# Expert stage of an attention and mixture-of-experts kernel: 256-row tiles, first- and second-layer products in turn, a one-pass product

## The chip, the cores and the metric

One NeuronCore of a Trainium2 chip runs the whole program. TensorE (PE in the profile; its weight loads are PEld) multiplies, VectorE (DVE), ScalarE (ACT) and GpSimd (POOL) do elementwise work, SyncE (SP) issues most transfers. The metric is the device time of one execution in microseconds (us).

## What is computed

The reference adds a banded attention to the residual stream, then a mixture of experts with the two best of eight. The expert part sets the stage that is changed:

```python
x = x + attention(layernorm(x))            # x: 16 x 512 x 256
n = layernorm(x)                           # 8192 tokens of 256
gating = softmax(n @ Wg + bg)              # 8 experts
top_k_indices = argsort(gating)[..., -2:]
h1 = n @ W1[e] + b1[e]; h3 = n @ W3[e] + b3[e]      # 256 -> 512
h = silu(h1 * h3)
expert_outputs = h @ W2[e] + b2[e]                  # 512 -> 256
mixed = sum(topk_w * topk_out)
x = x + mixed @ Wf + bf
```

The kernel folds Wf into W2 beforehand. Each token goes to two experts, so the experts handle 16384 rows in all.

## The kernel before

**Attention stage** (`build_attention`). A loop over 16 batches of 512 tokens. For each batch DVE chooses the two experts of each token, and POOL (`place`, `scatter`) computes each row's place in its expert's region of the DRAM scratch `routed` and writes the rows there: four indirect DMAs (L712, one for 128 tokens) for the first choice and, later in the step, four for the second. A row of `routed` is 520 16-bit words: the normalised token in a high and a low half (256 float16 each) and 8 words of meta data, which are token number, both gates, and which expert was first. `expert_tables` (DVE) then writes for each expert the number of tiles, the number of tiles before it and where the region ends; `fill` writes 512 neutral rows there. POOL ends the stage by waiting for all scatters. `expert_scales` (DVE) makes the powers of two by which products are unscaled.

**Expert stage** (`build_experts`). Each engine runs the same loop nest: experts 0 to 7, and for each a hardware loop over its tiles of `FT` = 512 rows (`NB` = 4 blocks of 128). `g` counts tiles over all experts. Every product is made of three float16 products (high by high, high by low, low by high). Per tile:

- SP (L1427): loads `tile_rows` (520 KB) once PE has transposed the tile before. With the first tile of an expert it also issues the fill and the 2 x 768 KB of weights of the next expert (L165, L1421).
- PE: `hidden` (L1468) for m = 0 to 3: 12 products of 512 columns each into `p_h`, which has two buffers; then `result` (L1479) for m = 0 to 3: 12 products of 256 columns each into `p_y`. Between result 1 and result 2 it transposes the next tile (L1453, 16 transposes into `p_t`). So within a tile all hidden products come before all result products.
- ACT, for each m: first factor t1 out of `p_h` with scale and bias (L1517), silu hf (L1522), high half of h (L1526); then the high half of the next tile's columns xt (L1508, 2 instructions) and yw = y x gate (L1532, 4 instructions).
- DVE, for each m: second factor t3 with scale and bias (L1573), a drain, product t1 x t3 (L1577), low half of h (L1566, `split`); then the low half of xt (L1542), the gate words picked from the row's meta data (L1547 to L1559), and y out of `p_y` (L1587, 2 instructions).
- POOL, for each of 4 blocks: a tiny instruction that carries the wait for yw (L85, "tick") and an indirect DMA that adds 128 rows of yw into `out` (L1599).

A token may appear in the tiles of two experts, so the additions of one tile must have landed before those of the next start: ACT waits on `s_sc` before it writes yw, which has one buffer. xt, h, y, `p_y` and `tile_rows` have one buffer as well.

Of the kernel before, what the change touches and what calls it, by code (L numbers as in the profile page):

```python
# [5 lines left out]
F32 = mybir.dt.float32  # L6
# [9 lines left out]
P = 128  # L16
# [15 lines left out]
FT = 512  # L32
NB = FT // P
KC = HID // P
TOKENS = B * S
REGION = TOKENS + FT
META = 8

M_TOKEN, M_GATES, M_FIRST = 0, 2, 6
# [39 lines left out]
def wait_on_tick(nc, pool, tick, column, sem, value):  # L79


    if isinstance(value, int) and value <= 0:
        return
    pool.wait_ge(sem, value)
    nc.gpsimd.tensor_tensor(tick[:, column:column + 1], tick[:, NB:NB + 1], tick[:, NB:NB + 1], ALU.add)  # L85

# [72 lines left out]
T_COUNT, T_FIRST, T_FILL = range(3)  # L159


def fill(nc, sp, io, kept, e, s_fill):

    at = sp.value_load(kept["table"][0:1, T_FILL, e:e + 1], min_val=e * REGION, max_val=e * REGION + TOKENS)
    sp.dma_start(io["routed"][bass.ds(at, FT), :].rearrange("(p b) r -> p b r", p=P), kept["fill_rows"][:]).then_inc(s_fill, 16)  # L165


def build_setup(nc, io, keep):

    with ExitStack() as ctx:  # L170
# [80 lines left out]
        def _(pool):  # L251
# [5 lines left out]
            nc.gpsimd.memset(keep["tick"][:], 0.0)  # L257
# [211 lines left out]
def build_attention(nc, io, keep):  # L469
    with ExitStack() as ctx:  # L470
# [188 lines left out]
        def _(pool):  # L659
# [16 lines left out]
            def place(b):  # L676
# [3 lines left out]
                gate_words = words[:, :, M_GATES:M_GATES + 4].bitcast(F32)  # L680
# [3 lines left out]
                nc.gpsimd.tensor_copy(gate_words[:, :, 0], gw[0][:])  # L684
                nc.gpsimd.tensor_copy(gate_words[:, :, 1], gw[1][:])
                nc.gpsimd.tensor_copy(words[:, :, M_FIRST:M_FIRST + 2].bitcast(F32)[:, :, 0], first[0][:])
# [22 lines left out]
            def scatter(b, j):  # L709

                for t in range(NT):
# [211 lines left out]
        def _(dve):  # L923
# [146 lines left out]
            def expert_tables():  # L1070
# [11 lines left out]
                nc.vector.tensor_scalar(cnt_f[:], cnt_i[:], 1.0, None, ALU.max)  # L1082
                dve.drain()
                nc.vector.tensor_copy(table[:, T_COUNT, :], cnt_f[:])
                for e in range(NE):
                    nc.vector.tensor_tensor(first_f[:, e + 1:e + 2], first_f[:, e:e + 1], cnt_f[:, e:e + 1], ALU.add)
                    dve.drain()
                nc.vector.tensor_copy(table[:, T_FIRST, :], first_f[:, 0:NE]).then_inc(s_tab, 1)

            def expert_scales():  # L1090
# [19 lines left out]
                nc.vector.tensor_scalar(keep["h_scale"][:], keep["h_scale"][:], W_TOP, None, ALU.mult)  # L1110

# [223 lines left out]
def build_kept(nc, ctx):  # L1335
    def sb(name, shape, dt=F32):
# [3 lines left out]
            "runs": sb("runs", [P, NT + 1, NE]), "expert_row": sb("expert_row", [P, NE]), "tick": sb("tick", [P, NB + 1])}  # L1340
# [32 lines left out]
def build_experts(nc, io, kept):  # L1373
    with ExitStack() as ctx:
# [10 lines left out]
        tile_rows = sb("tile_rows", [P, NB, ROW], U16)  # L1385
        meta_next = sb("meta_next", [P, NB, META], U16)
        meta = sb("meta", [P, NB, META], U16)
        gate = sb("gate", [P, NB])
        gate_2 = sb("gate_2", [P, NB])
        xt = [sb(f"xt_{n}", [P, NC, FT], F16) for n in ("hi", "lo")]  # L1390
        t1 = [sb(f"t1_{p}", [P, FT]) for p in range(2)]
        t3 = [sb(f"t3_{p}", [P, FT]) for p in range(2)]
        hf = [sb(f"hf_{p}", [P, FT]) for p in range(2)]
# [3 lines left out]
        p_h = pb("p_h", [P, 2, 2, FT])  # L1397
        p_y = pb("p_y", [P, 2, 2, D])
        p_t = pb("p_t", [P, 2, NC, FT], F16)

        s_w = [sem(f"s_w{e}") for e in range(NE)]
        s_fill, s_rows, s_t, s_tc, s_meta = sem("s_fill"), sem("s_rows"), sem("s_t"), sem("s_tc"), sem("s_meta")
        s_h, s_t1, s_t3, s_p, s_silu, s_hi, s_lo = (sem(n) for n in ("s_h13", "s_t1", "s_t3", "s_prod", "s_silu", "s_hhi", "s_hlo"))
        s_y, s_yb, s_yw, s_sc = sem("s_y"), sem("s_yb"), sem("s_yw"), sem("s_ysc")
        s_next = sem("s_next")
        block = ctx.enter_context(nc.Block())
        MAX_TILES = TOKENS // FT

        def tiles(eng, body):

            for e in range(NE):
                count = eng.value_load(kept["table"][0:1, T_COUNT, e:e + 1], min_val=1, max_val=MAX_TILES)
                first = eng.value_load(kept["table"][0:1, T_FIRST, e:e + 1], min_val=e, max_val=e * MAX_TILES)
                with eng.Fori(0, count) as j:
                    body(e, j, first + j)

        @block.sync
        def _(sp):
# [4 lines left out]
            def load(e, j, g):  # L1423

                sp.wait_ge(s_t, g)
                sp.wait_ge(s_next, g)
                sp.dma_start(tile_rows[:], io["routed"][bass.ds(e * REGION + j * FT, FT), :].rearrange("(b p) r -> p b r", p=P)).then_inc(s_rows, 16)  # L1427

            for e in range(NE):
                if e:  # L1430
                    sp.wait_ge(s_fill, 16 * e)
                count = sp.value_load(kept["table"][0:1, T_COUNT, e:e + 1], min_val=1, max_val=MAX_TILES)
                first = sp.value_load(kept["table"][0:1, T_FIRST, e:e + 1], min_val=e, max_val=e * MAX_TILES)
                load(e, 0, first)
# [3 lines left out]
                with sp.Fori(1, count) as j:  # L1438
                    load(e, j, first + j)
            last = sp.value_load(kept["table"][0:1, T_FIRST, NE - 1:NE], min_val=NE - 1, max_val=NE * MAX_TILES)  # L1440
            count = sp.value_load(kept["table"][0:1, T_COUNT, NE - 1:NE], min_val=1, max_val=MAX_TILES)
            load(0, 0, last + count)

        @block.tensor
        def _(pe):
            def transposes(g):

                pe.wait_ge(s_rows, 16 * g + 16)
                pe.wait_ge(s_tc, 4 * g)
# [7 lines left out]
            transposes(0)  # L1457

            def hidden(e, g, m):
# [212 lines left out]
```

## Time and profile before

| | us |
|---|---|
| median of 3 runs | 1624.34 (1618.4 to 1628.37) |
| profiled execution, its own time | 1636.08 |
| its span, first to last instruction | 1634.3 |
| attention stage (until the first tile load is issued) | 998.35 |
| expert stage, from there to the end | 635.95 |

The span is the time between the first and the last instruction on the core. An engine's busy time is the sum of its instructions; a wait is put down to what released it. "Chain that ended last" is followed back from the last instruction of the kernel, at each step to whatever let it start. The granted clock is TensorE's, 1.00 being 2.4 GHz and 0.50 being 1.2 GHz.

### The profile page before, as it was taken

How to read it: one execution, taken by the hardware profiler on the slowest of the kernel's cores; microseconds unless marked ns; L12 is line 12 of the kernel's file. 1: busy time of each engine (PE TensorE's matmuls, PEld its weight loads, DVE VectorE, ACT ScalarE, POOL GpSimd, SP SyncE). 2: the span in 40 equal slices, each digit the busy share in tenths (PEclk: the TensorE clock that was granted, in tenths of full speed). 3: DMA queues.
4: the chain of work that ended last, by engine and by line, in shares of the span. 5: the costliest groups of instructions: out<-in, count | busy, mean ns of one | idle time of the engine just before them, and what ended most of it. 6: DMA issues, size and time to landing. Idle time of an engine off the chain costs nothing. (4 is left out here: it accounts for less than half of the span.)

```text
span 1634.3 us, 44444 instructions
## 1 busy us (share of the span) xinstructions
PE 1391.7 (85%) x17368; PEld 846.5 (52%) x17368; DVE 1009.0 (62%) x2063; ACT 915.7 (56%) x1403; POOL 745.2 (46%) x977
## 2 busy tenths in 40 slices
PE   6668888888878889888887624999999999999997
PEld 5534454445544455444554422556565656666664
DVE  4235677685676856667566442667676767676765
ACT  1345667554665555645444302786666666666665
POOL 2022226445574454744436552343545444444545
PEclk9877998988988888888766656999999999999999
DMA  6375354534555354453532313353534443443333
GB/s 141 133 171 132 90 165 118 168 100 142 143 149 159 100 149 132 129 137 101 144 104 73 100 39 131 65 108 54 118 98 71 110 114 54 90 83 66 53 66 45
DMA packets 148767, 177.40 MB, mean 109 GB/s; under 512 B 37489, under 2 KB 120945, under 8 KB 148609
## 3 DMA queue, kind: packets, MB, share of 16 engines
q1 hardware_dynamic: 107968, 118.77, 26.4%
q0 software_dynamic: 27456, 33.85, 12.0%
q10 hardware_dynamic: 13184, 22.56, 4.5%
q8 instruction: 112, 1.84, 0.5%
q14 instruction: 47, 0.38, 0.1%
HBM read 86.41 MB, written 91.05 MB: 109 GB/s over the span
## 5 line engine op out<-in xcount | busy, mean ns | idle before, releaser
L988 DVE TENSOR_REDUCE mx<-p_max 128x4 f32<-128x736 f32 (+1 forms) x256 | 219.3, 857 | 240.6 <-PE p_max L1228 204.0
L814 ACT ACTIVATE probs<-p_exp,unscale 128x736 f32<-128x736 f32 (+1 forms) x256 | 210.4, 822 | 211.5 <-PE p_exp L1228 158.0
L1599 POOL DMA_INDIRECT out<-yw,meta x148 | 239.7, 1620 | 37.4 <-issue 37.4
L85 POOL TENSOR_TENSOR tick<-tick 128x1 f32<-128x1 f32 x148 | 100.7, 680 | 318.8 <-ACT yw L1532 318.8
L1517 ACT ACTIVATE t<-p_h,b,undo 128x512 f32<-128x512 f32 x148 | 115.0, 777 | 99.8 <-PE p_h L1468 97.4
L1573 DVE TENSOR_SCALAR t<-p_h,undo,b 128x512 f32<-128x512 f32 x148 | 119.4, 807 | 81.4 <-PE p_h L1468 81.4
L1259 PE MATMUL p_out<-probs,v 64*32 64x184 f32 (+1 forms) x4096 | 159.3, 357 | 8.3 <-issue 6.0
L674 POOL TENSOR_TENSOR qk_lo<-qf,qk_hi 128x512 f16<-128x512 f32 x64 | 83.9, 1311 | 168.6 <-ACT qk_hi L798 168.3
L1566 DVE SCALAR_TENSOR_TENSOR h_lo<-hf,h_scale,h_hi 128x512 f16<-128x512 f32 x148 | 111.1, 751 | 71.0 <-ACT h_hi L1526 71.0
L1221 PE MATMUL p_max<-mask,ident_bf 64*64 64x368 bf16 (+1 forms) x1024 | 93.8, 356 | 67.3 <-DVE mx L988 60.3
L1468 PE MATMUL p_h<-xt_hi,w_hi 128*128 128x512 f16 x496 | 147.5, 379 | 0.9 <-issue 0.4
L1468 PE MATMUL p_h<-xt_hi,w_lo 128*128 128x512 f16 x496 | 147.5, 379 | 0.0
L1468 PE MATMUL p_h<-xt_lo,w_hi 128*128 128x512 f16 x496 | 147.5, 379 | 0.0
L712 POOL DMA_INDIRECT routed<-rows,slots x128 | 128.3, 1002 | 36.4 <-issue 36.4
L1479 PE MATMUL p_y<-w_lo,h_hi 128*128 128x256 f16 x496 | 135.2, 273 | 0.0
L1479 PE MATMUL p_y<-w_hi,h_lo 128*128 128x256 f16 x496 | 135.2, 273 | 0.0
L1479 PE MATMUL p_y<-w_hi,h_hi 128*128 128x256 f16 x496 | 135.2, 273 | 0.0
L1221 PE MATMUL p_exp<-mask,ident_bf 64*64 64x368 bf16 (+1 forms) x1024 | 93.0, 345 | 39.2 <-ACT probs L814 33.9
L1577 DVE TENSOR_TENSOR t<-t 128x512 f32<-128x512 f32 x148 | 102.5, 692 | 20.0 <-ACT t L1517 6.2
L1526 ACT ACTIVATE h_hi<-hf,h_scale 128x512 f16<-128x512 f32 x148 | 106.8, 722 | 12.1
L1532 ACT ACTIVATE yw<-y,gate 128x256 f32<-128x256 f32 x148 | 63.1, 496 | 81.9 <-DVE y L1587 81.9
L796 ACT ACTIVATE qf<-p_sh,qk_bias,unscale 128x512 f32<-128x512 f32 x64 | 49.8, 777 | 103.6 <-PE p_sh L1196 91.5
(251 smaller groups left out, 2991.0 us busy)
## 6 DMA issues: line engine op xcount, KB each, us to landing
tile_rows<-routed SPq DMA_DIRECT2D x38, 520.0 KB
qk_dram<-qk_hi SPq DMA_DIRECT2D x128, 128.0 KB
qs<-qk_dram SPq DMA_DIRECT2D x64, 192.0 KB, 4.4
ks<-qk_dram SPq DMA_DIRECT2D x64, 192.0 KB, 5.3
x_in<-in_x SPq DMA_DIRECT2D x16, 512.0 KB, 4.5
qk_dram<-qk_lo SPq DMA_DIRECT2D x64, 128.0 KB
w_mat<-in_W ACTq DMA_DIRECT2D x16, 512.0 KB, 5.3
out<-x_sb SPq DMA_DIRECT2D x16, 512.0 KB
```

The lines of the kernel that those rows point to most:

```text
L712: nc.gpsimd.indirect_dma_start(out=io["routed"], out_offset=bass.IndirectOffsetOnAxis(ap=slots[b % 3][:, j, t:t + 1], axis=0), in_=rows[b ...
L814: nc.scalar.activation(probs[r % 3][:, :, 0:hi - lo].rearrange("p (e s) w -> p e s w", e=2), p_exp[:, :, 0:2 * WIN].rearrange("p e (s w) - ...
L988: nc.vector.tensor_reduce(out=maxes, in_=p_max[:, :, 0:2 * WIN].rearrange("p e (s w) -> p e s w", s=2)[:, :, :, 0:hi - lo], axis=AX.X, op= ...
L1221: nc.tensor.matmul(out, keep["ident_bf"][Q * e:Q * e + Q, Q * e:Q * e + Q], keep["mask"][Q * e:Q * e + Q, None, off:off + hi - lo].to_broa ...
L1259: last = nc.tensor.matmul(p_out[32 * g:32 * g + 32, half, lo:hi], v[b % 3][rows_of, k, 4 * gk + g, :], probs[r % 3][rows_of, g, 0:hi - lo] ...
L1468: last = nc.tensor.matmul(p_h[:, m % 2, k, :], w[e][a][:, k, HID * c + P * m:HID * c + P * m + P], xt[x][:, c, :], start=(n == 0 and c == ...
L1479: last = nc.tensor.matmul(p_y[:, b // 2, b % 2, :], h[a][:, m, P * b:P * b + P], w[e][v][:, 2, D * m:D * m + D], start=(m == 0 and n == 0 ...
L1517: nc.scalar.activation(t1[m % 2][:], p_h[:, m % 2, 0, :], ACT.Identity, bias=kept["b13"][:, 0, e, m:m + 1], scale=kept["undo13"][:, 0, e:e ...
L1526: nc.scalar.activation(h[0][:, k, :], hf[k % 2][:], ACT.Copy, scale=kept["h_scale"][:, e:e + 1]).then_inc(s_hi, 1)
L1566: nc.vector.scalar_tensor_tensor(h[1][:, k, :], hf[k % 2][:], kept["h_scale"][:, e:e + 1], h[0][:, k, :], ALU.mult, ALU.subtract).then_inc ...
L1573: nc.vector.tensor_scalar(t3[m % 2][:], p_h[:, m % 2, 1, :], kept["undo13"][:, 1, e:e + 1], kept["b13"][:, 1, e, m:m + 1], ALU.mult, ALU.a ...
L1599: nc.gpsimd.indirect_dma_start(out=io["out"].rearrange("b s d -> (b s) d"), out_offset=bass.IndirectOffsetOnAxis(ap=meta[:, b, M_TOKEN:M_T ...
```

## The change

- **Tile size.** `FT` is 256 (`NB` = 2). The fill stays at 512 rows (`FILL`), and an expert has at least two tiles (`MIN_TILES`). The number of tiles of an expert is its rows divided by `FT`, rounded up.
- **Order on PE.** The stage is pipelined by one tile. In the body of tile g PE runs hidden(0) and hidden(1) of g, result(0) of the tile before (`p`), the transposes of tile g + 1, hidden(2) and hidden(3) of g, and result(1) to result(3) of `p`. The first body has no result part; four results follow after the last body. The first tile of each expert is written out as straight code, since its `p` belongs to the expert before, and the others run in a hardware loop.
- **p_h** has four buffers of [2, 256] (one for each m), `p_y` is [2, 256].
- **One-pass product.** DVE computes (p_h + b3') x t1 in one instruction for each m (L1573 and L1577 become one). Both unscaling factors are put into ACT's first factor (`undo`), and `expert_scales` rescales b1 and b3 to fit.
- **Wider ACT and DVE steps.** silu, high half and split work on two m at once (512 columns), as does y on the whole tile; xt is copied by one ACT and one DVE instruction. In ACT's order: factors 0, 1, issue of the words load, factor 2, `high_columns` of the next tile, factor 3, silu and high half for q = 0 and 1, then yw of the tile before.
- **Meta data.** A row has 6 words of it: token, gate, second gate. The gate that counts is written into the row itself: before the second group of scatters of a batch POOL waits for the first group to have landed, copies the second gate over the first, and drains. The experts load only the first 512 words of a row with the tile; ACT issues a separate small DMA (`load_words`, 256 x 8 bytes) for token and gate.
- **POOL** copies the token numbers into a tile of its own before each scatter (in place of the tick), and drains. ACT's words load waits until both token columns of the tile before are copied. The landing of each block's scatter has a semaphore of its own (`s_sc[b]`).

The diff, cut to its core:

```diff
-FT = 512
+FT = 256
 NB = FT // P
+MIN_TILES = 2
+FILL = MIN_TILES * FT
...
-META = 8
-M_TOKEN, M_GATES, M_FIRST = 0, 2, 6
+META = 6
+M_TOKEN, M_GATE, M_SECOND = 0, 2, 4
+USED = 4
...
             def scatter(b, j):
+                if j:
+                    words = rows[b % 3][:, :, 2 * D:ROW]
+                    pool.wait_ge(s_scat[b % 3], 128 * (b // 3) + 64)
+                    nc.gpsimd.tensor_copy(words[:, :, M_GATE:M_GATE + 2].bitcast(F32)[:, :, 0],
+                                          words[:, :, M_SECOND:M_SECOND + 2].bitcast(F32)[:, :, 0])
+                    pool.drain()
...
         def tiles(eng, body):
             for e in range(NE):
+                body(e, load_last(eng, e - 1) if e else None, e - 1)
+                count, first = load_count(eng, e), load_first(eng, e)
+                with eng.Fori(0, count - 1) as j:
+                    body(e, first + j, e)
...
+            def load(at, g):
+                after(sp, s_t, g)
+                sp.dma_start(tile_rows[:], io["routed"][bass.ds(at, FT), 0:2 * D].rearrange("(b p) r -> p b r", p=P)).then_inc(s_rows, 16)
...
+            def hidden(e, p, m):
                 if m == 0:
-                    pe.wait_ge(s_tc, 4 * g + 4)
+                    pe.wait_ge(s_tc, XT_PARTS if p is None else XT_PARTS * p + 2 * XT_PARTS)
+                if m % 2 == 0 and p is not None:
+                    pe.wait_ge(s_p, KC * p + m + 2)
...
             def result(e, g, m):
                 if m == 0:
-                    pe.wait_ge(s_yb, 2 * g)
-                pe.wait_ge(s_lo, 4 * g + (m + 1))
+                    after(pe, s_y, g)
+                if m % 2 == 0:
+                    pe.wait_ge(s_lo, 2 * g + m // 2 + 1)
...
+            def body(e, p, before):
+                if e and before != e:
+                    pe.wait_ge(s_w[e], 32)
+                hidden(e, p, 0)
+                hidden(e, p, 1)
+                if p is not None:
+                    result(before, p, 0)
+                transposes(1 if p is None else p + 2)
+                hidden(e, p, 2)
+                hidden(e, p, 3)
+                if p is not None:
+                    for m in range(1, KC):
+                        result(before, p, m)
...
+            def high_columns(g):
                 act.wait_ge(s_t, g + 1)
+                after(act, s_h, KC * g)
+                nc.scalar.activation(xt[:, 0], p_t[:, 0, 0:NC], ACT.Copy).then_inc(s_tc, 1)
+            def first_factor(e, g, m):
+                act.wait_ge(s_h, KC * g + m + 1)
+                nc.scalar.activation(t1[m][:], p_h[:, m, 0, :], ACT.Identity, bias=kept["b13"][:, 0, e, m:m + 1],
+                                     scale=kept["undo"][:, e:e + 1]).then_inc(s_t1, 1)
+            def silu(e, g, p, q):
+                act.wait_ge(s_p, KC * g + 2 * q + 2)
+                nc.scalar.activation(hf[q][:], t3[q][:], ACT.Silu)
+                act.drain()
+                if p is not None:
+                    act.wait_ge(s_r, 2 * p + q + 1)
+                nc.scalar.activation(h[0][:, 2 * q:2 * q + 2, :], hf[q][:], ACT.Copy, scale=kept["h_scale"][:, e:e + 1]).then_inc(s_hi, 1)
+            def load_words(at, g):
+                after(act, s_tok, NB * g)
+                act.dma_start(words[:], io["routed"][bass.ds(at, FT), 2 * D:2 * D + USED].rearrange("(b p) r -> p b r", p=P)).then_inc(s_words, 16)
+            def weighted(g):
+                act.wait_ge(s_words, 16 * g + 16)
+                act.wait_ge(s_y, g + 1)
                 for b in range(NB):
+                    after(act, s_sc[b], 16 * g)
+                    nc.scalar.activation(yw[:, b, :], y[:, b, :], ACT.Copy,
+                                         scale=words[:, b, M_GATE:M_GATE + 2].bitcast(F32)).then_inc(s_yw, 1)
...
+            def body(e, p, at):
+                g = 0 if p is None else p + 1
+                first_factor(e, g, 0)
+                first_factor(e, g, 1)
+                if p is not None:
+                    load_words(at, p)
+                first_factor(e, g, 2)
+                high_columns(g + 1)
+                first_factor(e, g, 3)
+                silu(e, g, p, 0)
+                silu(e, g, p, 1)
+                if p is not None:
+                    weighted(p)
...
+            def product(e, g, m):
+                dve.wait_ge(s_t1, KC * g + m + 1)
+                nc.vector.scalar_tensor_tensor(t3[m // 2][:, m % 2, :], p_h[:, m, 1, :], kept["b13"][:, 1, e, m:m + 1], t1[m][:],
+                                               ALU.add, ALU.mult).then_inc(s_p, 1)
...
+            def body(e, p, before):
+                g = 0 if p is None else p + 1
+                for m in range(KC - 1):
+                    product(e, g, m)
+                copy_columns(g + 1)
+                product(e, g, KC - 1)
+                split(e, g, 0)
+                if p is not None:
+                    take_result(before, p)
+                split(e, g, 1)
...
+            def body(g):
                 for b in range(NB):
+                    if b == 0:
+                        after(pool, s_sc[NB - 1], 16 * g)
+                    pool.wait_ge(s_yw, NB * g + (b + 1))
+                    nc.gpsimd.tensor_tensor(tokens[:, b:b + 1], words[:, b, M_TOKEN:M_TOKEN + 2].bitcast(I32),
+                                            nought[:], ALU.add).then_inc(s_tok, 1)
+                    pool.drain()
                     nc.gpsimd.indirect_dma_start(out=io["out"].rearrange("b s d -> (b s) d"), out_offset=bass.IndirectOffsetOnAxis(
+                        ap=tokens[:, b:b + 1], axis=0), in_=yw[:, b, :], in_offset=None,
+                        bounds_check=TOKENS - 1, oob_is_err=False, compute_op=ALU.add).then_inc(s_sc[b], 16)
```

## Rows read from the trace of the kernel before

**Rows 1.** Busy time by stretch: us of each engine, then PEclk, DMA share, GB/s.

```profile
1108.00:1600.00 492.00, 491.03 (x3308) 303.70 (x3309) 343.35 (x626) 321.70 (x534) 231.60 (x240) 1.00 0.41 81
```

**Rows 2.** Chain that ended last, two tiles: start us, us, what.

```profile
1209.39 10.52 PE p_h L1468 x48
1219.91 2.62 PE p_y L1479 x24
1223.42 2.62 PE p_y L1479 x24
1226.04 10.36 PE p_h L1468 x48
```

**Rows 3.** Groups by line, expert stage: x count, busy us, mean ns, idle before.

```profile
L1517 ACT ACTIVATE t<-p_h,b,undo 128x512 f32<-128x512 f32 x148 | 115.0, 777 | 99.8 <-PE p_h L1468 97.4
L1566 DVE SCALAR_TENSOR_TENSOR h_lo<-hf,h_scale,h_hi 128x512 f16<-128x512 f32 x148 | 111.1, 751 | 71.0 <-ACT h_hi L1526 71.0
L1526 ACT ACTIVATE h_hi<-hf,h_scale 128x512 f16<-128x512 f32 x148 | 106.8, 722 | 12.1
...
L1532 ACT ACTIVATE yw<-y,gate 128x256 f32<-128x256 f32 x148 | 63.1, 496 | 81.9 <-DVE y L1587 81.9
...
L1587 DVE SCALAR_TENSOR_TENSOR y<-p_y,undo,b_rows 128x512 f32<-128x512 f32 x74 | 52.1, 746 | 8.5 <-PE p_y L1479 8.5
...
L1508 ACT ACTIVATE xt_hi<-p_t 128x512 f16<-128x512 f16 x76 | 41.1, 592 | 46.3 <-PE p_t L1453 46.3
```

**Rows 4.** Line L839, ACT's DMA issue: duration ns min/median/max, then its landing.

```profile
L839 ACTq DMA_DIRECT2D w_mat<-in_W x16: 390/390/395, 125.3 to 819.1; - x16
...
DMA to landing us min/median/max: 3.6/5.3/9.2
```

**Rows 5.** Timeline, 1202 to 1217: start us, us, engine, line, instruction.

```profile
1202.58 0.59 PE L1468 MATMUL p_h<-xt_hi,w_lo 128*128 128x512 f16 x2
...
1203.22 0.78 ACT L1517 ACTIVATE t<-p_h,b,undo 128x512 f32<-128x512 f32 x1 [0.49 <-PE p_h L1468]
...
1203.89 0.62 ACT L1522 ACTIVATE hf<-t 128x512 f32<-128x512 f32 x1
...
1204.59 0.72 ACT L1526 ACTIVATE h_hi<-hf,h_scale 128x512 f16<-128x512 f32 x1
...
1213.39 1.82 POOL L1599 DMA_INDIRECT out<-yw,meta  x1 [0.16 <-issue]
...
1216.62 1.06 POOL L85 TENSOR_TENSOR tick<-tick 128x1 f32<-128x1 f32 x1
```

**Rows 6.** Timeline of ACT at the end of the kernel.

```profile
1623.69 1.70 ACT L1532 ACTIVATE yw<-y,gate 128x256 f32<-128x256 f32 x4 [2.16 <-DVE y L1587]
```

**Rows 7.** Timeline of POOL at the end of the kernel.

```profile
1624.28 0.18 POOL L85 TENSOR_TENSOR tick<-tick 128x1 f32<-128x1 f32 x1 [7.73 <-ACT yw L1532]
1625.00 1.55 POOL L1599 DMA_INDIRECT out<-yw,meta  x1 [0.54 <-issue]
1626.03 0.75 POOL L85 TENSOR_TENSOR tick<-tick 128x1 f32<-128x1 f32 x1
...
1630.82 1.55 POOL L1599 DMA_INDIRECT out<-yw,meta  x1 [0.16 <-issue]
```

**Rows 8.** Chain that ended last, start of the expert stage.

```profile
998.35 3.70 DMA tile_rows<-routed
1002.09 1.90 PE p_t L1453 x16
```

**Rows 9.** DMA issues by line: count, KB each, median us to landing.

```profile
w_lo<-w_split SPq DMA_DIRECT2D x7, 768.0 KB, 8.6
```

**Rows 10.** Timeline of POOL at the end of the attention stage.

```profile
959.06 1.11 POOL L712 DMA_INDIRECT routed<-rows,slots  x1 [0.82 <-issue]
...
993.20 0.96 POOL L712 DMA_INDIRECT routed<-rows,slots  x1 [0.30 <-issue]
```

**Rows 11.** Groups of ACT by line, expert 0's tiles, 1024 to 1108.

```profile
L1522 ACT ACT_TABLE_LOAD x5 | 6.4, 1283 | 0.1
```

More of the change, by code:

```diff
@@ L76, in wait, with after @@
     eng.wait_ge(sem, value)
-def wait_on_tick(nc, pool, tick, column, sem, value):
+def after(eng, sem, value):
     if isinstance(value, int) and value <= 0:
         return
-    pool.wait_ge(sem, value)
-    nc.gpsimd.tensor_tensor(tick[:, column:column + 1], tick[:, NB:NB + 1], tick[:, NB:NB + 1], ALU.add)
+    eng.wait_ge(sem, value)
 LEAD_BATCHES = 2
@@ L1437, in _ @@
                     weights(e + 1)
[L1438 to L1442, printed above, removed]
+                count, first = load_count(sp, e), load_first(sp, e)
+                with sp.Fori(0, count - 1) as j:
+                    load(e * REGION + FT + j * FT, first + j + 1)
+            last_tile = load_last(sp, NE - 1)
+            load(0, last_tile + 1)
         @block.tensor
@@ L1481, in result @@
                                                 skip_group_check=True)
[L1482 to L1499 removed]
+                if m % 2:
+                    last.then_inc(s_r, 1)
@@ L1501, in _ @@
+            transposes(0)
+            last_tile = tiles(pe, body)
+            for m in range(KC):
+                result(NE - 1, last_tile, m)
         @block.scalar
         def _(act):
-            def copy_parts(g):
+            def high_columns(g):
                 act.wait_ge(s_t, g + 1)
-                act.wait_ge(s_h, 4 * g)
-                for c in range(NC):
-                    nc.scalar.activation(xt[0][:, c, :], p_t[:, 0, c, :], ACT.Copy).then_inc(s_tc, 1)
-            copy_parts(0)
@@ L1536, in _, with copy_columns @@
+            for e in range(NE):
+                body(e, load_last(act, e - 1) if e else None, at)
+                count, first = load_count(act, e), load_first(act, e)
+                with act.Fori(0, count - 1) as j:
+                    body(e, first + j, e * REGION + j * FT)
+                at = e * REGION + count * FT - FT
+            last_tile = load_last(act, NE - 1)
+            load_words(at, last_tile)
+            weighted(last_tile)
         @block.vector
         def _(dve):
-            def copy_parts(g):
+            def copy_columns(g):
@@ L1592, in _ @@
+            copy_columns(0)
+            take_result(NE - 1, tiles(dve, body))
         @block.gpsimd
         def _(pool):
[L1594 to L1596 removed]
+            def body(g):
                 for b in range(NB):
[L1598 to L1601 removed]
@@ L1609, in build_routing_kept @@
+            with pool.Fori(1, last_tile + 1) as g:
+                body(g)
+            for b in range(NB):
+                pool.wait_ge(s_sc[b], 16 * last_tile + 16)
 def build_routing_kept(nc, ctx, keep):
```

198 lines of the change are left out of this document (63 added, 135 removed).

## The prediction

> **What bounds the kernel now.** I read the page's busy shares first, then busy time by stretch, to see whether the expert stage has one limit or several. In its body, 1108 to 1600 us, PE is busy 491.03 of 492.00 us at a granted clock of 1.00, which is the 2.4 GHz level; ACT has 321.70 and POOL 231.60 [rows 1]. The chain that ended last confirms it: it is nothing but p_h, p_y, p_t, and p_h again, with no wait between. So TensorE's stream is the limit, and only three things can win time: fewer columns, less at the head and the tail, or the stalls of single stretches.
>
> Prices come from the same chain [rows 2]. 48 products of 512 columns take 10.36 us, 215.8 ns each; 24 of 256 columns take 2.62 us, 109.2 ns each; the 16 transposes between 1222.53 (1219.91 + 2.62) and 1223.42 take 0.89 us, 55.6 ns each. A 512-row tile is 10.36 + 2 x 2.62 + 0.89 = 16.49 us, and the run of rows repeats so.
>
> **Fewer rows.** Routing the reference's own inputs by its own rule gives 2810, 1338, 1049, 2780, 706, 2752, 2637 and 2312 rows for the eight experts. In 512-row tiles that is 6+3+3+6+2+6+6+5 = 37 tiles (the trace has 148 yw instructions, four a tile: 37, [rows 3]). In 256-row tiles it is 11+6+5+11+3+11+11+10 = 68. PE's work per new tile is 48 hidden products and 24 result products, now all of 256 columns with a weight load each, as the p_y ones have today, and 8 transposes: 72 x 109.2 + 8 x 55.6 = 7.86 + 0.45 = 8.31 us. 37 x 16.49 = 610.1; 68 x 8.31 = 565.1. This is the gain, 45 us, if the other engines let PE run.
>
> The Trainium skill ("TensorE: Matmul & The Clock Gate", Back-to-back issue gap) says that in a real stream with weight loads N=128 runs at about 81 ns and N=512 at about 131 ns, so that small N is dearer by column; between them 256 would be near 98 ns, and 96 hidden products would take 9.4 us where 48 took 6.3, a loss. The trace disagrees: 215.8 and 109.2 ns [rows 2].
>
> **Does a tile fit in 8.31 us on the others?** ACT per instruction: t 777, h_hi 722, yw 496, xt_hi 592 ns [rows 3], hf 0.62 us [rows 5]; yw (256 wide) against h_hi (512 wide, same form) gives 0.88 ns a column, so a first factor of 256 is 777 - 226 = about 550 ns. Four of these, one xt_hi, two hf, two h_hi, two yw and a DMA issue of 0.39 [rows 4]: 2.20 + 0.59 + 1.23 + 1.44 + 0.99 + 0.39 = 6.9 us. DVE: four products of about 0.5 (half to all of the 0.75 of a 512-wide one, not shown in the trace; it decides nothing), a copy of about 0.4, two splits of 0.75 and one y of 0.75: 4.7 us [rows 3]. Both fit; what matters is the order. Count from the end of hidden(3)'s slot; PE needs 1.97 (18 products) for result 1 to 3, then 2.62 for the next hidden(0) and (1).
>
> Loop one, PE-ACT-DVE. ACT starts 0.21 after the slot's end (last pair 1202.58, slot end 1203.01, t at 1203.22); start to start, t to hf is 0.67, hf to h_hi 0.70 [rows 5]; the first of these is t's length less 0.11, and h_hi to the next hf is likewise taken as 0.63. high_columns 0.21, last factor 0.70, hf 1.15, h_hi 1.85 to 2.57, split to 3.3, take_result to 4.05. result(p, 0), which waits for it, is due at 4.59: 0.5 us spare. xt is ready at 0.85, due at 1.97.
>
> Loop two, ACT-POOL-ACT, is new: load_words on ACT waits until POOL has copied both token columns of the tile before. The second h_hi ends at 3.90, yw follows y at 4.1. From yw's start [rows 6] to the second tick's end (1626.78, [rows 7]) is 3.09 us: yw, tick, 0.54 gap, a scatter of 1.55, tick. So the tokens are copied at 7.2, the DMA is issued until 7.8, the third factor runs until 8.3, and high_columns is due at 8.52. Spare 0.2 here, 0.7 with loop one's slack behind it. Value loads sit ahead of the first factor, where ACT has 1.2 us of waiting anyway. Behind the waiting load_words stand ACT's third factor and the next tile's columns, so PE waits when this chain is late by more than 0.7. The words themselves are issued at 7.8 and wanted at 8.31 + 4.1: 4.6 us. Their landing isn't shown; nearest rows: a 520 KB tile 3.70 [rows 8], w_mat 3.6 at best and 9.2 at worst [rows 4]. I take 3.7, hidden. The scatters' landing (at most 1634.3 - 1632.37 = 1.9 us for the last, [rows 7]) is over at about 11; the next yw(1) is at 12.8. So I take no stall in the steady state.
>
> **Expert changes.** A change costs PE 10.52 - 10.36 = 0.16 now [rows 2] with two value loads; then three loads, at about 15 places: 15 x 0.3 = 4.5 us. After each first tile SP queues the fill and 1.5 MB of weights, whose last part needs 8.6 us [rows 9]; one words load and one scatter fall into each burst. If these land as late as 9.2, PE loses 9.2 - 4.6 - 0.7 = 3.9; if as early as 3.7, nothing. I take 1 us, 7 times: 7.
>
> **The head.** POOL ends the attention stage alone: last scatter 993.20 to 994.16, with 0.30 between two [rows 10]. The last batch's second group now waits until the first has landed, then copies the gates and drains. Landing is between 1.9 (above) and 4.2 (994.16 to the next stage's first load at 998.35, [rows 8]); with 2.5, the copy 0.2, and the gap after a drain of 0.82 for the usual 0.30 [rows 10] it is 3.2, and for the batch before 1.0: together 4 us, uncovered (3 to 6). In earlier batches POOL idles for ACT and this is hidden, as are DVE's extra scale and table lines behind the scatters.
>
> First load at 1002.4, landed 3.0 later (3.70 for twice the bytes), 8 transposes at the 1.2 GHz level 0.95 (16 took 1.90, [rows 8]), one copy 0.6: first product at 1007.1. Two hidden rounds at that level 5.2: 1012.3. The second rows are queued behind fill and weights: w_lo's 8.6 from 1004.8 puts them at 1014.0. Transposes, hidden(2) and (3): 1017.1, and 0.85 for the columns, which nothing covers in this body: 1017.9.
>
> **Sum.** 67 bodies x 8.31 = 556.8: 1574.7. Changes 4.5, bursts 7: 1586.2. hidden(3) of the last tile ends 1.97 before, 1584.2. Tail from there: splits 4.7, results 0 and 1 from 4.08 to 5.39, 2 and 3 to 6.7, take 6.9 to 7.65, yw, first scatter at 9.0, second 10.95 to 12.5, landed 14.4: 1598.6. Against the span of 1634.3 (execution 1636.08) that is 35.7 less. Included is that expert 0 loses its two table loads a tile, 1.28 us each in its present loop [rows 11], since the loop is now entered with silu's table. The three runs' median, 1624.34, is 11.7 below the profiled time; I take the saving off it: 1588.6.
>
> **Rivals.** (A) Loop two is longer than its slack. A drain's gap of 0.82 instead of 0.54, a scatter of 1.82 for 1.55 and a tick of 1.06 for 0.75 [rows 5] add 0.28 + 0.27 + 0.31 = 0.9 to the 7.8 us loop: 8.7 a tile, 0.39 x 68 = 27 us, 1616: no change. For: loops are balanced within 0.2 us. Against: these rarely meet.
> (B) Slower: the words' landing. A cycle runs issue, landing, yw, scatter, tokens, next issue: landing + 3.4. It sets the tile from a landing of 4.9; 5.7 makes 9.1 a tile, 0.8 x 68 = 54, and the kernel 1.1% slower, 1643. For: w_mat's median is 5.3. Against: that is 512 KB behind other loads, and words are 2 KB on ACT's own queue.
> (C) 256-column products don't hide their weight load in the hidden part, as the page above has it: each 10 ns on 72 x 68 products cost 49 us, 1638. p_y's 24 in 2.62 speak against it.
> (D) Bursts and changes cost nothing: 1577, inside the forecast's range.
>
> **Chances.** Forecast with (D) 0.75 (own range 1568 to 1608), (A) 0.12, (B) 0.07, (C) 0.03, slower in another way 0.03. The range reaches over most of (A): 1566 to 1616. Faster by over 1% (under 1608) 0.77, within 1% 0.11, slower by over 1% 0.12; 1% is about what a measurement of this kernel can tell from no change, the three runs spanning 10 us.
>
> **What would show it.** Right: 68 tiles, period 8.3, p_h 109 ns apart, PE without idle time in the body, no wait of p_y on y, no table loads in expert 0, the expert stage starting some 4 us later. Wrong: PE idle before p_y or p_h of over 0.3 a tile, traced to ACT's third factor behind the token copy (A) or to yw behind the words (B); product spacing over 112 (C); attention longer by more than 6.

## The result: slower, and where the time went

| | before | changed |
|---|---|---|
| median of 10 runs each, us | 1621.45 (1615.74 to 1628.37) | 1712.19 (1699.52 to 1720.91) |
| ratio to before | | 1.055, 95% interval 1.052 to 1.059 |
| span of the profiled execution, us | 1634.3 | 1710.5 |

The forecast was 1588.6 us, a gain of 2.2%. The kernel became 5.5% slower. Busy time of the changed kernel in the body of its expert stage (us, then PE, PEld, DVE, ACT, POOL with counts, PEclk, DMA share, GB/s):

```profile
1100.00:1690.00 590.00, 506.87 (x4591) 428.82 (x4588) 251.90 (x463) 344.03 (x638) 205.47 (x233) 0.96 0.38 68
```

Against [rows 1] PE is no longer the limit: it is busy in 506.87 of 590 us, where it was 491.03 of 492. No other engine is near full either; ACT is at 58% and POOL at 35%. So the stage is held by a chain of waits, not by any engine's work. The waits of the changed kernel from 1020 to 1690 us (who waited for whom, us in total, times, longest):

```profile
DVE t L1596 <- ACT t L1539: 312.1, 133, 7.1
POOL out L1634 <- issue: 282.3, 132, 8.0
POOL tokens L1631 <- DMA out<-yw,tokens: 149.7, 62, 3.1
ACT t L1539 <- POOL tokens L1631: 125.7, 58, 2.4
PEld p_h L1491 <- DVE t L1596: 96.9, 55, 6.3
ACT yw L1559 <- DMA out<-yw,tokens: 89.0, 62, 4.7
```

Read it from PE upwards: PE (L1491) waits for DVE's product, DVE for ACT's factor, ACT for POOL's token copy, POOL for the landing of its own scatter. And between copy and scatter POOL stands for 282 us in "issue", that is, for nothing that this view can name. The POOL timeline of the changed kernel shows where it stands, and that this repeats (start us, us, line, instruction, idle before):

```profile
1307.97 1.55 POOL L1634 DMA_INDIRECT out<-yw,tokens  x1 [0.93 <-issue]
1309.00 0.74 POOL L1631 TENSOR_TENSOR tokens<-words,nought 128x1 int32<-128x1 int32 x1
1312.65 1.55 POOL L1634 DMA_INDIRECT out<-yw,tokens  x1 [2.90 <-issue]
1316.55 0.18 POOL L1631 TENSOR_TENSOR tokens<-words,nought 128x1 int32<-128x1 int32 x1 [2.34 <-DMA out<-yw,tokens]
1317.66 1.55 POOL L1634 DMA_INDIRECT out<-yw,tokens  x1 [0.93 <-issue]
1318.69 0.75 POOL L1631 TENSOR_TENSOR tokens<-words,nought 128x1 int32<-128x1 int32 x1
1326.61 1.55 POOL L1634 DMA_INDIRECT out<-yw,tokens  x1 [7.17 <-issue]
```

The first scatter of a tile starts at 1307.97, the second at 1312.65, the next tile's first at 1317.66: this tile takes 4.68 + 5.01 = 9.69 us (the median of all 67 steps from tile to tile is 9.75). Before, two scatters were 1.94 us apart in [rows 7], with a gap of 0.16. Now the gap in front of the second is 2.90 us, and 7.17 where a burst of weights is on the way. Nothing stands there but POOL's `drain`, put there so that the token copy is done before the scatter reads it. The same place in the chain that ended last (start us, us, what), and the scatter's landing by line (source L1634):

```profile
1309.52 0.22 POOL tokens L1631
1309.75 2.15 issue
1311.89 0.03 POOLq L1634
...
1312.65 3.72 DMA out<-yw,tokens
...
1319.21 0.22 POOL tokens L1631
1319.43 6.42 issue
```

```profile
DMA to landing us min/median/max: 2.7/3.8/8.9
```

The chain calls the stretch "issue", but the drain has a record of its own, which shows when one asks for its line (L1633; duration in ns, min/median/max):

```profile
L1633 POOLq DRAIN  x136: 303/1857/9066, 1020.8 to 1703.0; - x136
```

The first scatter starts at 1307.97; with the median of 3.8 us it has landed at 1311.8, and the drain lets go at 1311.89. For the scatter started at 1317.66, inside a burst, the DMA issues of the stretch 1319.2 to 1322.9 give a landing of 8.1, so at 1325.8, and the drain lets go at 1325.85. Taken one by one from the same trace, all 68 drains that stand behind the first scatter of a tile end 0.07 to 0.09 us after that scatter's landing, while the landings range from 3.1 to 8.9 us.

Why the landing is late in a burst shows in the DMA rows of 1319.2 to 1322.9. The first two tell what moved in that stretch, the last is the issue:

```profile
DMA packets 245, 1.18 MB, mean 319 GB/s; under 512 B 32, under 2 KB 32, under 8 KB 245
...
q1 hardware_dynamic: 245, 1.18, 96.1%
...
out<-yw,tokens POOLq DMA_INDIRECT x1, 8.1
```

No packet of the scatter's queue (q0) is there in 3.7 us, only SP's fill and weights (q1). In the quiet tile the scatter's packets begin about 2 us after its start; here more than 5 us pass. The Trainium skill ("DMA: Bandwidth & Descriptors", Queues, rings and completion order) says that a DMA engine takes turns between queues only at the ends of packets of some 9 to 17 descriptors. The 3.7 us without q0 fit that, but no run here counts descriptors.

That gives theory T: **a drain of POOL also waits until the indirect DMA ahead of it has landed.** The two scatters of a tile then run one after the other, landing included, and since the next tile's first token copy waits for the second's landing anyway, a tile costs two full round trips: 3.8 + 0.9 us from the first scatter to the second, 3.8 + 1.3 us from there to the next tile's first, 9.8 us in all. Rivals: (F) a drain behind a scatter costs a fixed 2.9 us; (A) the loop over token copy, words load and ACT's third factor sets the tile by itself.

### The profile page after: what moved, and what is told of

It reads as the page before. It is cut to its first block and busy times, and to the rows that moved or that the text cites. A ratio compares the mean times of both kernels' runs of the same rounds, so it can differ in the third digit from the quotient of the medians.

```text
span 1710.5 us, 47748 instructions
## 1 busy us (share of the span) xinstructions
PE 1364.5 (80%) x18656; PEld 966.6 (57%) x18656; DVE 887.4 (52%) x1833; ACT 905.1 (53%) x1473; POOL 700.7 (41%) x953
## 5 line engine op out<-in xcount | busy, mean ns | idle before, releaser
L1491 PE MATMUL p_h<-xt_parts,w_hi 128*128 128x256 f16 x1824 | 283.9, 280 | 74.7 <-DVE xt_parts L1592 74.7
L1634 POOL DMA_INDIRECT out<-yw,tokens x136 | 211.8, 1557 | 289.2 <-issue 289.2
L1596 DVE SCALAR_TENSOR_TENSOR t<-p_h,b,t 128x256 f32<-128x256 f32 x272 | 129.6, 483 | 334.3 <-ACT t L1539 322.7
L1491 PEld LDWEIGHTS p_h<-xt_parts,w_hi 128*128 128x128 f16 x1824 | 176.1, 100 | 110.5 <-DVE t L1596 87.9
L1539 ACT ACTIVATE t<-p_h,b,undo 128x256 f32<-128x256 f32 x272 | 145.5, 559 | 158.8 <-POOL tokens L1631 125.7
L1491 PE MATMUL p_h<-xt_parts,w_lo 128*128 128x256 f16 x912 | 179.2, 279 | 0.0
L1631 POOL TENSOR_TENSOR tokens<-words,nought 128x1 int32<-128x1 int32 x136 | 62.9, 463 | 186.6 <-DMA out<-yw,tokens 154.4
L1559 ACT ACTIVATE yw<-y,words 128x256 f32<-128x256 f32 x136 | 68.6, 507 | 119.4 <-DMA out<-yw,tokens 93.5
L1503 PE MATMUL p_y<-w_hi,h_lo 128*128 128x256 f16 x456 | 125.8, 276 | 0.0
L1235 PEld LDWEIGHTS p_max<-mask,ident_bf 64*64 64x64 bf16 x1024 | 30.2, 106 | 150.7 <-DVE mx L992 83.6
```

Source lines behind the costliest of these rows:

```text
L1235: nc.tensor.matmul(out, keep["ident_bf"][Q * e:Q * e + Q, Q * e:Q * e + Q], keep["mask"][Q * e:Q * e + Q, None, off:off + hi - lo].to_broa ...
L1491: last = nc.tensor.matmul(p_h[:, m, k, :], w[e][a][:, k, HID * c + P * m:HID * c + P * m + P], xt[:, x, c, :], start=(n == 0 and c == 0), ...
L1503: last = nc.tensor.matmul(p_y[:, b, :], h[a][:, m, P * b:P * b + P], w[e][v][:, 2, D * m:D * m + D], start=(m == 0 and n == 0 and b == 0), ...
L1539: nc.scalar.activation(t1[m][:], p_h[:, m, 0, :], ACT.Identity, bias=kept["b13"][:, 0, e, m:m + 1], scale=kept["undo"][:, e:e + 1]).then_i ...
L1596: nc.vector.scalar_tensor_tensor(t3[m // 2][:, m % 2, :], p_h[:, m, 1, :], kept["b13"][:, 1, e, m:m + 1], t1[m][:], ALU.add, ALU.mult).the ...
L1634: nc.gpsimd.indirect_dma_start(out=io["out"].rearrange("b s d -> (b s) d"), out_offset=bass.IndirectOffsetOnAxis(ap=tokens[:, b:b + 1], ax ...
```

## The experiments

Each kernel's profile is one execution, and the attention stage alone ends up to 13 us earlier or later from one execution to the next. The experts' part is therefore read from the traces, from the issue of the first tile load to the end of the span (us). The kernels behind "two drains", "explicit wait", "no weights" and the two variants of the kernel before were timed once each.

| kernel | first tile load | end | expert stage |
|---|---|---|---|
| before | 998.35 | 1634.3 | 636.0 |
| changed | 993.62 | 1710.5 | 716.9 |
| one drain a tile | 997.68 and 996.21 | 1594.4 and 1592.4 | 596.7 and 596.2 |
| two drains in place of each | 996.79 | 1721.8 | 725.0 |
| one drain, explicit wait | 993.06 | 1737.9 | 744.8 |
| changed, no weights | 1002.73 | 1688.4 | 685.7 |
| before, with drains | 989.71 | 1809.0 | 819.3 |
| before, 256 rows | 1001.00 | 1717.1 | 716.1 |
| one drain, bursts split | 994.25 and 1001.26 | 1582.6 and 1589.6 | 588.4 and 588.3 |

### One drain a tile instead of two

```diff
                 for b in range(NB):
                     if b == 0:
                         after(pool, s_sc[NB - 1], 16 * g)
-                    pool.wait_ge(s_yw, NB * g + (b + 1))
-                    nc.gpsimd.tensor_tensor(tokens[:, b:b + 1], words[:, b, ...], nought[:], ALU.add).then_inc(s_tok, 1)
-                    pool.drain()
+                        pool.wait_ge(s_yw, NB * g + 1)
+                        nc.gpsimd.tensor_tensor(tokens[:], words[:, :, ...][:, :, 0], nought[:], ALU.add).then_inc(s_tok, 1)
+                        pool.drain()
+                    else:
+                        pool.wait_ge(s_yw, NB * g + (b + 1))
+                        nc.gpsimd.tensor_tensor(tick[:, 0:1], tick[:, 1:2], tick[:, 1:2], ALU.add)
```

ACT's words load waits for one token copy a tile accordingly, and for its own last yw.

> The changed kernel, but POOL copies both token columns in one instruction before the first scatter of a tile and drains once; before the second scatter stands the tiny tick of the kernel before instead of copy and drain. Theory T (a drain of POOL waits until the indirect DMA before it has landed, so that the two scatters of a tile run one after the other, landing included; in the changed kernel 2 x (3.77 landing + 1.1) = 9.74 us a tile): the second scatter starts about 1.94 us after the first, the loop of POOL falls to about 3.8 + 1.1 + 1.9 = 6.9 us, PE sets the tile again at about 8.3 to 8.5, and 68 tiles give 1712 - 68 x 1.3 = about 1620 us, or less where the bursts of weights no longer hold the drain. Rival F (the drain costs a fixed 2.9 us behind a scatter, whatever has landed): the same for this kernel, but the waits of 7 us at expert changes stay in some other place. Rival A (the loop from token copy over the words load and ACT's third factor sets the tile): a period above 9 us stays, 1680 or more.

Measured: 1590.65 us, 0.978 of the kernel before (0.973 to 0.983). Repeated in five rounds:

> The kernel of e1 once more, in more rounds, on the same chip as e9 so that the two can be compared: again about 1590 us, 0.978 of the kernel before.

1591.55 us, 0.978 again (0.974 to 0.983). POOL's timeline and busy time by stretch in the first of these two:

```profile
1316.04 1.56 POOL L1639 DMA_INDIRECT out<-yw,tokens  x1 [1.03 <-issue]
...
1317.99 1.56 POOL L1639 DMA_INDIRECT out<-yw,tokens  x1 [0.16 <-issue]
```

```profile
1100.00:1560.00 460.00, 455.63 (x4374) 408.36 (x4372) 242.53 (x439) 324.35 (x602) 194.33 (x221) 1.00 0.47 84
```

The scatters are 1.95 us apart, PE is busy for 455.63 of 460 us at the 2.4 GHz level, and 120 us are gone from the expert stage. The 1620 us of the expectation were too high since they took off only the steady tiles' share; with the second drain gone, the bursts hold POOL for less too.

This run alone doesn't part T from F, and it doesn't rule out (A) either, since the edit shortens (A)'s loop as well: the words load now waits for a copy ahead of both scatters. The changed kernel's own trace rules (A) out. There ACT has written the tile's first yw at 1315.35, and POOL takes it up only at 1316.55, when the scatter before has landed, as the POOL timeline above shows. (A)'s loop had 1.2 us to spare.

```profile
1314.84 0.51 ACT L1559 ACTIVATE yw<-y,words 128x256 f32<-128x256 f32 x1 [0.16 <-DVE y L1607]
```

### A second drain, and an explicit wait

```diff
                     pool.drain()
+                    pool.drain()
```

> The changed kernel with two drains in place of each one before a scatter. Theory T: the second drain finds nothing outstanding and costs only what a drain costs on its own (the gap of 0.93 us before the first scatter has one drain and nothing in flight; at most that much more): two a tile, so at most 68 x 1.9 = 126 us and as little as 68 x 0.3 = 20 us more than 1712. Rival F (a fixed 2.9 us for each drain that has a scatter before it): the gap before the second scatter grows from 2.9 to about 5.8 us, and the tile by 2.9 + 0.9: 1712 + 68 x 3.8 = 1970.

Measured: 1723.57 us. POOL's timeline in that kernel:

```profile
1314.80 1.55 POOL L1635 DMA_INDIRECT out<-yw,tokens  x1 [1.01 <-issue]
...
1319.55 1.55 POOL L1635 DMA_INDIRECT out<-yw,tokens  x1 [2.97 <-issue]
```

And the added drain's own record (its line, L1634, in ns):

```profile
L1634 POOLq DRAIN  x136: 41/41/41, 1023.5 to 1717.7; - x136
```

The gap with nothing in flight grows from 0.93 to 1.01, the one behind a scatter from 2.90 to 2.97: a drain that finds nothing to wait for costs 0.08 us. F would have wanted 5.8 in place of 2.97, so F falls. The 11 us more (8 us in the expert stage) are less than the 20 that the expectation gave as the least. The other way round, the drain is left out and POOL waits for the landing by its semaphore (in the kernel with one drain a tile):

```diff
                         pool.wait_ge(s_yw, NB * g + (b + 1))
+                        pool.wait_ge(s_sc[0], 16 * g + 16)
```

> The kernel of e1 (one drain a tile), with an explicit wait: before the second scatter POOL also waits until the first scatter's own semaphore says that it has landed. No drain is there. Theory T (the second drain of the changed kernel did nothing but this): landing 3.77 us, tick 0.18, gap 0.54, so the second scatter starts about 4.5 us after the first and the loop is 3.8 + 1.2 + 4.5 = 9.5 us a tile: 1590 + 68 x 1.2 + some 25 at the weight bursts = about 1695. Rival (the drain costs by itself, landing is earlier than that): a scatter spacing well under 4 us and a time near 1590 to 1620.

Measured: 1739.73 us. The second scatter starts 4.55 us after the first, as T expects:

```profile
1307.45 1.56 POOL L1640 DMA_INDIRECT out<-yw,tokens  x1 [1.05 <-ACT yw L1561]
1311.28 0.18 POOL L1639 TENSOR_TENSOR tick<-tick 128x1 f32<-128x1 f32 x1 [2.27 <-DMA out<-yw,tokens]
1312.00 1.84 POOL L1640 DMA_INDIRECT out<-yw,tokens  x1 [0.54 <-issue]
```

The explicit wait spaces the two scatters as the drain did, and with (A)'s loop as short as in the kernel with one drain. The run is slower by 27 us than the changed kernel and by 45 than expected. The next first scatter of this stretch starts at 1317.52, a tile of 10.07 us; over the stage it is 10.6, not the 9.5 expected. What differs from the changed kernel is the second scatter: it stays longer on POOL (1.84 instead of 1.55 us here) and lands a median of 4.1 us after its start, not 3.8. Why wasn't followed up; the experiment shows that a wait for the landing is enough to bring the loss back, not that drain and wait cost the same.

### No bursts of weights

```diff
-        w = [kept["w_first"]] + [[sb(f"w_{n}{e}", ...) for n in ("hi", "lo")] for e in range(1, NE)]
+        w = [kept["w_first"]] * NE
...
                     fill(nc, sp, io, kept, e + 1, s_fill)
-                    weights(e + 1)
...
-                    pe.wait_ge(s_w[e], 32)
+                    pass
```

> The changed kernel with all its drains, but no expert's weights are loaded in the expert stage: all experts use the first expert's, so that the work is the same and the seven bursts of 1.5 MB are gone (the fills stay). The output is another one. Theory T (a drain waits for the landing of the scatter before it, and in a burst this landing is late by some 4.3 us): tiles at expert changes take 9.7 us like the others instead of 14.1, so 7 x 4.3 = 30 us less, about 1682, or 1690 if the fills alone hold it by a microsecond. Rival F (a drain's cost doesn't depend on transfers): the gaps of 7 to 8 us stay and the time is 1705 to 1712.

Measured: 1690.11 us, 22 less than the changed kernel; all experts compute with the first one's weights here. Its longest wait of POOL before a scatter is 3.6 us where it was 8.0, and the landings behind it:

```profile
POOL out L1633 <- issue: 257.6, 134, 3.6
```

```profile
DMA to landing us min/median/max: 2.7/3.8/4.5
```

The drain changed its length with the transfers, from at most 8.0 to at most 3.6, without being touched. That is T. The 22 us are too small a price for the bursts, since the attention stage ended 9 us later in this execution: the expert stage is 31 us shorter (716.9 against 685.7), as the expectation's 30. One of the seven bursts falls before the first scatter; the other six cost some 5 us each.

### A drain in the kernel before

```diff
                     wait_on_tick(nc, pool, kept["tick"], b, s_yw, 4 * g + (b + 1))
+                    pool.drain()
```

> The kernel before, with one drain of POOL put between the tick and each scatter, nothing else. Theory T: the four scatters of a tile start about 4.7 to 4.9 us apart instead of 2.0, landing included; the chain from the first yw of a tile to the landing of the fourth becomes 1.3 + 3 x 4.8 + 3.8 = 19.5 us, more than the 16.5 of PE, so the tile takes about 19.5 and the kernel 37 x 3 = 110 us more, about 1730. Rival F would give the same spacing outside the weight bursts but no longer spacing inside them; T gives spacings of 7 us and more there. Rival A (it is not the drain): the time of the kernel before, 1621.

Measured: 1810.68 us, 184 more than before; forecast were 110. POOL, and then the three largest waits (1030 to 1780 us):

```profile
1322.07 1.55 POOL L1600 DMA_INDIRECT out<-yw,meta  x1 [0.86 <-issue]
...
1326.62 1.55 POOL L1600 DMA_INDIRECT out<-yw,meta  x1 [2.77 <-issue]
...
1331.22 1.55 POOL L1600 DMA_INDIRECT out<-yw,meta  x1 [2.83 <-issue]
...
1335.89 1.55 POOL L1600 DMA_INDIRECT out<-yw,meta  x1 [2.88 <-issue]
...
1342.87 1.55 POOL L1600 DMA_INDIRECT out<-yw,meta  x1 [0.86 <-issue]
```

```profile
POOL out L1600 <- issue: 340.9, 139, 8.2
ACT yw L1532 <- DVE y L1587: 257.7, 35, 14.0
DVE meta L1554 <- DMA out<-yw,meta: 197.3, 35, 12.2
```

One line in another kernel gives the same spacing of 4.6 us, and 8.6 to 10.0 us in the six bursts, as T wants and F doesn't. The tile becomes 20.8 us, not 19.5: between the fourth scatter and the next first lie 7.0 us, for in this kernel DVE's copy of the meta data waits for the landings too, and y, yw and the tick come behind it. That term was left out of the expectation. All 111 drains behind a scatter of the same tile end 0.07 to 0.09 us after its landing in this kernel too.

### Narrow tiles without the new order

```diff
-FT = 512
+FT = 256
```

with the counts of the semaphores halved to fit, and each PSUM buffer kept in a bank of its own. The rest is the kernel before.

> The kernel before with 256-row tiles and nothing else of the change (the work order of before, two passes for the product, meta data loaded with the tile, no drains on POOL; the PSUM tiles keep a bank for each buffer). 68 tiles. If the narrower tiles' saving of columns alone were the gain, 68 x 8.31 us would give about 1580. I expect the old order not to carry it: ACT has 19 and DVE 22 smaller instructions a tile, ACT about 4 x (0.55 + 0.40 + 0.50) + 0.8 + 1.0 = 7.6 us and DVE about 8.4 us of work in a tile of 8.31, with hidden and result products one after the other behind the same chain, so a tile of about 9.0 to 9.5 us and 1630 to 1665 in all.

Measured: 1720.12 us, as slow as the change, from another cause. The chain that ended last in one tile of it (start us, us, what; between these stand short handoffs):

```profile
1302.30 0.76 DVE y L1587
...
1303.96 0.56 ACT t L1517
...
1304.65 1.49 PE p_h L1468 x12
1306.16 0.56 ACT t L1517
...
1307.11 0.52 ACT h_hi L1526
...
1308.68 0.44 DVE t L1577
1309.14 0.42 ACT hf L1522
```

It goes from engine to engine, y at 1302.30 to y at 1312.07: 9.77 us a tile, PE busy for 535 of 600. I expected 9.0 to 9.5 from the engines' sums, and 1630 to 1665 in all. The sums missed the waits between them, and that expert 0's tiles take 12.2 us here, where ACT's two table loads a tile [rows 11] stand in this chain. So narrower tiles alone lose. What lets PE run 256-row tiles is the rest of the change taken together: the new order, the one-pass product, the wider steps and the separate words load. No run parts these from each other, and the new order with 512-row tiles wasn't run.

### The bursts that were left

In the kernel with one drain PE still stood still for 4.4 of 460 us. There the low parts of the weights are issued one tile later:

```diff
                     fill(nc, sp, io, kept, e + 1, s_fill)
-                    weights(e + 1)
+                    weights(e + 1, 0)
                 count, first = load_count(sp, e), load_first(sp, e)
-                with sp.Fori(0, count - 1) as j:
+                load(e * REGION + FT, first + 1)
+                if e + 1 < NE:
+                    weights(e + 1, 1)
+                with sp.Fori(1, count - 1) as j:
```

> The kernel of e1 with each burst of weights cut in two: high parts after an expert's first tile as before, low parts only after its second tile's load. In e1, PE still waits about 1.5 us at an expert change (11 us over the stage, for the second scatter's landing of 8 to 9.5 us). If what remains there comes from the length of the burst: the landings fall to about 6 us, and the kernel gains 5 to 10 us on e1's 1590 to reach 1580 to 1586; at the start the second tile's rows also come some 3 us sooner. If the transfers are hidden in e1 anyway: 1588 to 1592.

> The kernel of e5 once more. In its first trace PE stood still for 0.12 of 450 us in the body of the expert stage, against 4.4 of 460 in e1's, and the second tile came sooner at the start. If this is the whole difference, it is 5 to 9 us, about 1582 to 1586; if the single times of e5 were chance, the same as e8 within 3 us.

Measured: 1585.01 us, 0.974 (0.967 to 0.982), and in five rounds 1580.82 us, 0.972 (0.969 to 0.976). In the body of the second of these PE is busy for 449.55 of 450 us:

```profile
1100.00:1550.00 450.00, 449.55 (x4328) 404.96 (x4327) 240.52 (x434) 321.39 (x596) 191.34 (x217) 1.00 0.47 86
```

The trace shows that PE's stalls are gone. The medians are 6 and 11 us below those of the kernel with one drain, and the intervals of the ratios overlap. The expert stage of the traces says it better: 588.4 and 588.3 against 596.7 and 596.2, a gain of 8 us in both pairs. The way there was not quite the expected one: the landings in the bursts fell from 8.4 to 9.5 us to 6.4 to 8.1, not to 6. It is the fastest version found.

## Why the prediction was wrong

**Right: what bounded the kernel before, and the price of PE's work.** 68 tiles ran, hidden products start 109 ns apart (24 of them from 1200.19 to 1202.81 in the kernel with one drain, 2.62 us, the price of the p_y products in [rows 2]), and the table loads of [rows 11] are gone but for one at the start. Rival (C) is ruled out in the hidden part too. With it goes, for this stream, what the prediction drew from the figures of the Trainium skill ("TensorE: Matmul & The Clock Gate", Back-to-back issue gap), that narrow products are dearer by the column.

**Nearly right, in part by luck: the rest of the sum.** With the one drain the span is 1594.4 against 1598.6 forecast, and from the first scatter of the first tile (1025.46) to the first of the last (1588.98) it took 563.5 us, which is just what the sum has (1593.2 - 1029.7). But two errors of 3.5 us cancel in it, which is luck. Up to the last tile but one it took 556.4 us against 559.9 (1584.2 + 5.4 - 1029.7): expert changes and bursts together cost 7.9 us above 66 x 8.31, not 11.5. The last step took 7.1 us (1581.85 to 1588.98) against 3.6: the tail's sum let the last tile's first scatter go as soon as its yw was there, though the copy ahead of it waits for the landing of the scatter before. The tail from the last tile's first scatter is 5.4 us, as forecast. The span is 4.2 us shorter than forecast since the stage's first scatter came 4.2 us earlier. A slip of the head's sum is small: 1004.8 and 8.6 make 1013.4, not the 1014.0 written there.

**Wrong: the second drain, put at nothing.** The step that failed is in loop two, "The scatters' landing [...] is over at about 11; the next yw(1) is at 12.8. So I take no stall in the steady state", and behind it the second scatter 1.95 us after the first, as in the tail's sum. The ticks of the old trace were taken as the price of copy and drain: the 0.54 gap is a tick's, and no drain is in the forecast of a tile (a drain's gap of 0.82 is only in rival (A) and in the head), as if a drain waited for nothing but POOL's own instructions. The runs showed that the drain waits for the first scatter's landing: the second scatter starts 4.7 us after the first, not 1.95. In the prediction's own count it then lands near 14, not 11, and after the 12.4 at which the next tile's first yw is due. That closes a loop on POOL alone (scatter, landing, scatter, landing, copy) of 9.75 us in place of 8.31. Over the 67 steps from first to last tile: 67 x 9.75 = 653.3, and 681.2 were measured (1021.91 to 1703.11); the other 28 come from the six bursts, 4.7 us each. Together 117.7 us more than the 563.5 of the sum; the stage's first scatter came 8 us earlier than forecast and the tail was 2 longer, which makes the 112 us between 1598.6 and 1710.5. The landing itself was nearly right: the sum has 1.55 us on POOL and at most 1.9 behind it, 3.8 were measured.

**Rival (A) was the nearest, for the wrong reason and too small.** It had the drain's gap at 0.82 and 8.7 us a tile. It saw the loop ACT-POOL-ACT, while the loop that binds is POOL's own. The sign it named, ACT's third factor behind the token copy, is in the trace (125.7 us in the waits above), but the copy is itself late behind the drain and the landing. What came about had a chance of 0.03 in the forecast, "slower in another way".

**The trace of before held a warning.** Two places of its POOL timeline where a drain stands behind small copies in the attention stage; the first with a scatter just issued, the second with none in flight for microseconds:

```profile
970.12 0.96 POOL L712 DMA_INDIRECT routed<-rows,slots  x1 [0.30 <-issue]
...
971.63 0.18 POOL L686 COPY rows<-first 128x4 f32<-128x4 f32 x1
973.01 0.89 POOL L689 TENSOR_TENSOR runs<-runs,ranks 128x8 f32<-128x8 f32 x3 [1.20 <-issue]
```

```profile
407.36 0.18 POOL L686 COPY rows<-first 128x4 f32<-128x4 f32 x1
408.36 0.89 POOL L689 TENSOR_TENSOR runs<-runs,ranks 128x8 f32<-128x8 f32 x3 [0.81 <-issue]
```

The gap at the same drain was 0.4 us longer with a scatter 1.7 us old, and the next instruction started 2.9 us after that scatter. Where POOL waits for such a scatter by its semaphore, in the changed kernel, it goes on 2.5 us after the scatter's start (982.18 to 984.66). Two places prove nothing, but read for the difference between its instances and not for one figure, this row would have raised the question. I took 0.82 from one of the quiet ones [rows 10].

**Words load:** hidden in the steady state, landing 1.8 to 2.2 us (7.1 at most, in bursts), against the 3.7 taken; rival (B) didn't come about. **Bursts:** in the kernel with one drain PE stood still for some 8 us from the first scatter to 1581, bursts and expert changes together, against 11.5 forecast.

**The head:** POOL's new step between the two groups of scatters lasts from 983.14 to 986.31 in the changed kernel, 3.17 us where 0.30 was usual; the batch before it adds 0.3. Forecast were 3.2 and 1.0. Whether it costs this much at the end isn't shown: the first tile load comes at 989.7 to 1001.0 in the three traces with the old attention stage (996.4 in the mean) and at 993.1 to 1002.7 in the eight with the new one (997.0), a spread that hides 4 us.

## What to carry to other kernels

A wait that the timeline doesn't name ("issue") is to be priced from its longest instances and from what was in flight, not from one short one; a drain's own record, found by its line, tells how long it lasted. Before a drain, or any step that orders an engine, is put into a loop, ask what it may be waiting for besides that engine's own instructions, transfers above all. Where two steps need the order, do the copies for both first and drain once, ahead of the first transfer: here this turned a loss of 5.5% into a gain of 2.2%. Narrow tiles save padding but halve the time in which every round trip must fit; list the closed loops with their full latencies, the last tile's included. And where the sum meets the measured time, compare it step by step: here two errors cancelled.

## What was new about the hardware

A drain of POOL lasts until the indirect DMA ahead of it has landed: in the changed kernel 68 of 68 such drains, and in the kernel before with drains 111 of 111, ended 0.07 to 0.09 us after the landing, in quiet tiles and in bursts alike, and a drain with nothing left to wait for cost 0.08 us. The landing itself is 3.8 us from the scatter's start (2.7 to 8.9), and up to 5 us later behind 2 MB on another queue. Whether a drain waits for direct DMAs issued by POOL too wasn't tried.
